# Attention over sorted edges: the chain of running maxima spread over two groups, with the weighing and scoring in other quarters

## What was changed

The carries go from the second quarter to the third, the maxima from the third quarter to the first of the next group. TensorE's third and fourth chain products follow, into the fourth quarter and the next group's second. ScalarE's exponential goes into the next group, ahead of the one-hot rows. VectorE's two weighings, so far in the first and second quarters, go into the third quarter and the first of the next group; its two scorings, so far in the third and fourth, into the second and fourth.

```diff
+        def window_before(t):
+            if t.h % WG != 1:
+                return None
+            w = t.plus(-WG - 1)
+            return w if w.exists() else None
...
                 def period(t):                       # TensorE
-                    w = window_of(t)
+                    w, before = window_of(t), window_before(t)
                     old = t.plus(-LAG - 1)
                     for p in range(SG):
                         sums(old, p)
                         near(t if p < 2 else t.plus(1), (p + 2) % SG)
-                        if w:
-                            chain(t, w, p)
+                        if w and p == 0:
+                            chain(t, w, 0)
+                        if w and p == 1:
+                            chain(t, w, 1)
+                        if w and p == 3:
+                            chain(t, w, 2)
+                        if before and p == 1:
+                            chain(t, before, 3)
...
                 def period(t):                       # ScalarE
                     hot_columns(t.plus(1))
+                    w = window_before(t)
+                    if w:
+                        weights(w)
                     hot_rows(t.plus(-LAG))
                     weight_sums(t.plus(-LAG))
-                    w = window_of(t)
-                    if w:
-                        weights(w)
...
                 def period(t):                       # VectorE
-                    w = window_of(t)
+                    w, before = window_of(t), window_before(t)
                     ready, old = t.plus(-LAG), t.plus(-LAG - 1)
...
                         add(old, p, at)
-                        if p < 2:
-                            weigh(ready, p)
+                        if p == 0:
+                            weigh(old, 1)
+                        elif p == 2:
+                            weigh(ready, 0)
                         else:
-                            score(t, p - 2)
-                        if w and p < 3:
-                            (runs_alone, carries, maxima)[p](w)
+                            score(t, p // 2)
+                        if w and p == 0:
+                            runs_alone(w)
+                        if w and p == 2:
+                            carries(w)
+                        if before and p == 0:
+                            maxima(before)
```

## The computation

```python
q, k, v = (x @ Wq + bq), (x @ Wk + bk), (x @ Wv + bv)        # each (n, 8, 32)
scores = einsum('ehd,ehd->eh', q[src], k[dst]) / sqrt(32)
m = segment_max(scores, dst)
e = exp(scores - m[dst])
z = segment_sum(e, dst)
out = segment_sum(v[src] * (e / max(z[dst], 1e-16))[:, :, None], dst)
```

## Baseline

| | before |
|---|---|
| time, median of 3 (lowest to highest) | 4355.23 us (4340.26 to 4375.52) |
| the profiled execution: its own time, its span | 4378.37 us, 4376.6 us |
| mean granted clock of TensorE, whole span | 0.854 |
| VectorE (DVE) busy, share of the span | 3408.2 us, 78% |
| TensorE (PE) busy | 3123.2 us, 71% |
| ScalarE (ACT) busy | 2197.2 us, 50% |
| GpSimd (POOL) busy | 1963.1 us, 45% |
| DMA, mean over the span | 144 GB/s |

### Profiler output for the unedited kernel

The page is one execution under the profiler, slowest core; times in us unless marked ns, Lnnn a source line. Parts: engine busy times, 40 slices in busy tenths (PEclk is TensorE's granted clock), DMA queues, the critical chain, the costliest instruction groups (busy, mean ns, idle before and its releaser), DMA issues. The chain is left out here.

```text
span 4376.6 us, 55662 instructions
## 1 busy us (share of the span) xinstructions
PE 3123.2 (71%) x12662; PEld 2490.6 (57%) x12662; DVE 3408.2 (78%) x9121; ACT 2197.2 (50%) x5962; POOL 1963.1 (45%) x2404
## 2 busy tenths in 40 slices
PE   3545444667676667667774679888888988898865
PEld 2434333545555455455553557777777777777754
DVE  8999994767777677677776458888888888888877
ACT  3245442434444444344445556665666666666557
POOL 1000004555555555555540066666666666666400
PEclk9767776888888888788887989999999999999988
DMA  2111006656666656566644465555556655656361
GB/s 62 36 52 36 24 12 191 186 179 185 183 191 189 184 176 193 177 189 182 188 149 127 131 181 164 161 164 164 160 162 166 165 164 159 168 164 162 100 128 56
DMA packets 295231, 635.63 MB, mean 145 GB/s; under 512 B 78196, under 2 KB 147122, under 8 KB 294656
## 3 DMA queue, kind: packets, MB, share of 16 engines
q0 software_dynamic: 141312, 463.96, 37.1%
q1 hardware_dynamic: 153602, 168.11, 13.8%
HBM read 587.26 MB, written 44.65 MB: 144 GB/s over the span
## 5 line engine op out<-in xcount | busy, mean ns | idle before, releaser
L2407 POOL DMA_INDIRECT area<-d_xr,col x880 | 897.6, 1020 | 728.5 <-DVE area L2644 277.4
L1970 POOL DMA_INDIRECT low<-d_qv,col x516 | 522.9, 1013 | 418.3 <-DVE at_pv L2140 241.4
L2500 PE MATMUL ms_near_a<-low,ms_hotT 128*128 x1760 | 564.2, 403 | 126.1 <-DVE area L2613 71.6
L2016 PE MATMUL at_out<-at_pv,at_hot 128*128 128x264 f32 x1760 | 586.3, 464 | 29.9 <-DVE area L2182 16.1
L1996 PE MATMUL at_kx<-area,tab_c 128*128 x1760 | 535.1, 435 | 41.3 <-issue 30.6
L2501 PE MATMUL ms_near_c<-tab_c,ms_hotT 128*128 x1760 | 553.8, 397 | 0.0
L1970 POOL DMA_INDIRECT tab_c<-d_qv,col x352 | 355.2, 1009 | 285.5 <-DVE at_pv L2140 175.3
L1996 PEld LDWEIGHTS at_kx<-area,tab_c 128*128 128x128 f32 x1760 | 390.1, 224 | 129.7 <-issue 51.6
L2500 PEld LDWEIGHTS ms_near_a<-low,ms_hotT 128*128 128x128 f32 x1760 | 342.4, 198 | 209.1 <-issue 158.9
L2016 PEld LDWEIGHTS at_out<-at_pv,at_hot 128*128 128x128 f32 x1760 | 375.2, 227 | 111.5 <-issue 27.6
L2520 PE MATMUL ms_out<-ms_more,ms_hot 128*128 128x257 f32 x1408 | 381.8, 396 | 68.4 <-DVE ms_hot L2634 64.3
(11 more groups left out here) (366 smaller groups left out, 6571.8 us busy)
## 6 DMA issues: line engine op xcount, KB each, us to landing
tab_c<-by_dst_marks SPq DMA_DIRECT2D x110, 512.0 KB
ms_near_no<-by_src_near SPq DMA_DIRECT2D x110, 224.0 KB
area<-d_xr,col POOLq DMA_INDIRECT x880
d_qv<-low SPq DMA_DIRECT2D x10, 1120.0 KB, 5.0
low<-d_qv,col POOLq DMA_INDIRECT x528
d_xr<-mid_hm SPq DMA_DIRECT2D x5, 1128.8 KB, 5.9
tab_c<-d_qv,col POOLq DMA_INDIRECT x352
first_x<-in_x_dram SPq DMA_DIRECT2D x5, 1120.0 KB
```

Source lines behind the costliest of these rows:

```text
L1970: pool.indirect_dma_start(out=ring[t.slot][:, k, :], out_offset=None, in_=m.d_qv, in_offset=bass.IndirectOffsetOnAxis(ap=col[:, t.h, k, 0: ...
L2016: last = TE.matmul(out[:, p % 2, 0:AW], hot[:, t.h % 2, j, :], pv[:, t.h % 2, j].rearrange("p h d -> p (h d)"), start=(k == 0), stop=(k == ...
L2407: pool.indirect_dma_start(out=far_rows(t, p)[:, k, :], out_offset=None, in_=m.d_xr, in_offset=bass.IndirectOffsetOnAxis(ap=col[:, t.h, SPA ...
L2500: TE.matmul(near_a[:, (SPAN * p + k) % 4, 0:TW], rows, m.tab_a[:, bass.ds(at, TW)], start=True, stop=True)
```

## Measured

The edit saved 3.1% of the run time.

With the change the kernel takes 4224.21 us (median of 10 runs, 4197.06 to 4230.63); the kernel before, in runs beside it, 4356.83 us (4340.05 to 4375.52). The ratio is 0.9686, interval 0.9661 to 0.9710: 3.1% faster, 132.6 us.

What follows compares the result with a forecast made beforehand. The prediction took VectorE and TensorE waiting for each other in the attention as the bound. Half of 133 us of waits, 66 us, off 4355 us gave about 4290 us, 8 times in 10 between 4180 and 4385.

Steps and rivals of the forecast that it cites:

- VectorE and TensorE were each waiting for the other in the attention, and neither was full: Attention stage: VectorE works 220.79 of 300 us, TensorE 206.10, each waiting for the other in turn.
- VectorE's 133 us of waits: Carries 90.5 us plus reduction before the second scans 42.8 us; should vanish, 133 us being the most counted as gain.
- the 66 us: Gain counted for the attention stage: half of 133 us, as part of the wait moves to the next block addition.
- the ring has the slack for this: Half weighing moved into the next group (1.22 us) releases four gather rows about half a group later; no cost counted.
- TensorE's wait for the shifted scores, 113.9 us: TensorE's last chain step needs the scans of the quarter before, so the 113.9 us largely stays.
- The other side: Lower TensorE clock, and sums waiting about 0.5 us a group for ScalarE's exponential: about 4410 us; slower 0.15.

## Afterwards

### Why the prediction was right in direction and wrong in size

The main cause of the gain is when GpSimd's gathers are issued. A group of edges is worked in four quarters. In the kernel before, the two weighings of a group, which free the ring buffer for the next gathers, stood in neighbouring quarters, so the buffer came free at once and GpSimd issued the gathers of two groups in one run, 13.0 on average. During the second half of such a run TensorE's products are reported late, and VectorE stands: it was idle 53% of the time from a run's ninth gather to its sixteenth and 8% during the first eight. Of the recorded semaphore updates of TensorE 105 of 122 were over 1 us late from the ninth gather on and 4 of 162 during the first four; those of the other engines were never late. The change puts the two weighings half a group apart, the runs shrink to 7.0 gathers, and the stage gets 152.5 us shorter. That the moment of the gathers is enough was shown by the kernel before with nothing altered but two more waits on GpSimd, which split the runs in the same way (6.4 gathers): 4178.98 us, 0.957 of its time, 4.3% faster. With the gathers only started later and the runs left whole the kernel took 1.0216 of its time, so it is the splitting that helps. No run kept the new order of weighing and put the old long runs back, so it is not shown that the order adds nothing of its own.

- That VectorE and TensorE were each waiting for the other in the attention, and neither was full, was right: the change took idle time away, not work (VectorE busy 3408.2 us before, 3405.0 us after).
- The prediction held that VectorE's 133 us of waits at the carries and at the reduction before the second scans would vanish, because their products would now be queued a quarter ahead. This was right as an observation and wrong as a mechanism. They vanish as well (3.6 us left at the carries) with the chain left in its old place and only weighing and scoring moved, which takes 0.960 of the time of before. And with both chain products put back into the quarter in which VectorE needs them the kernel keeps its gain, 0.972 against 0.969, although 57.9 us of waits at the carries return. The chain's place was where the delay was seen, not where it came from. That the 133 us, named as the most, lie beside the measured 132.6 us is chance.
- The step that failed is the sum behind the 66 us: half of the 133 us was counted as returning at the block additions (VectorE adding a block's sums to the accumulator), and the later release of the ring buffer was put at nothing, because "the ring has the slack for this". On balance nothing came back at the additions: their waits fell from 223.6 to 163.8 us. And the term put at nothing was the gain itself: set alone, by the two waits on GpSimd, it took the kernel from 4372.54 us to 4178.98 us on one chip. Measured for the whole change were 132.6 us. The prediction spoke of the half weighing moved into the next group; in fact the first half moved too, by two quarters, and the second by three.
- The slack is not quite there either: VectorE's multiplication now waits 53.5 us for gathered rows, which it did not before.
- That TensorE's wait for the shifted scores, 113.9 us, largely stays came true, 138.8 us, but not for the reason given, that the last chain step needs the scans of the quarter before. With the chain left in place and only weighing and scoring moved that step needs them just the same, and TensorE waited 9.6 us.
- The other side was seen in ScalarE's exponential ahead of the one-hot rows, with about 0.5 us a group or 55 us, and in a lower clock. The exponential comes once for two groups and its two instructions take 0.28 and 0.17 us, so the sum should have been about 25 us. A little of it showed: TensorE's sums waited 19.9 us for ScalarE where they had waited 9.4 us. The clock did not fall: over 300 us of the stage 0.85 was granted, for 0.84 before.
- Spreading the chain, which the change is named for, brings nothing here and seems to cost. On one chip the order of weighing and scoring alone took 4173.22 us, and three kernels that had the chain spread as well took 4224.97 to 4229.35 us; VectorE's additions waited 64.7 us in the first and 151.6 to 160.6 us in the three. The change itself did not run on that chip, and why the spread chain costs was not tried.

What is left open: what in a gather delays the products. It is not the bytes, since gathers of half the bytes left the time at 0.9988. It is hardly the number of DMA packets: those gathers left 114432 packets on their queue over the whole kernel, where the kernel before has 141312, and half as many gathers, with 0.9212 of the time, had 107712. GpSimd's issuing of each gather, and the length of the runs, are left. Open is also whether the products themselves or only their semaphores are late, since the ends of matmuls are modelled in the trace. Length of run alone is not the whole rule: with the weighings in the first and third quarter of the same group the runs stay at 12.9 gathers, and the kernel still takes 0.9765 of the time.

### What to carry to other kernels

Moving an instruction that frees a buffer moves the transfers that wait for the buffer: list what each moved instruction releases, and look at the releasing queue's timeline, before pricing the waits at the place that the change is about. A wait whose releaser is not in the records, and that appears in several unlike instructions of one engine, was here the sign of a common delay outside them. An order on a busy engine can then be tried cheaply by adding waits to the queue alone.

### What the runs showed of the hardware

- TensorE's products can be reported many microseconds behind their records: in the kernel before, one recorded at 1519.77 us had its semaphore raised at 1529.22 us. It goes with long unbroken runs of indirect gathers on GpSimd: between 900 and 2030 us 290 of 674 recorded updates of TensorE's semaphores are over 1 us late, the longest by 11.6 us, and none of VectorE's, ScalarE's or GpSimd's. With half as many gathers, in runs of 3.8, none of TensorE's 814 is late. VectorE's waits at the carries, the reduction before the second scans and the additions come to 7.6 us there, and to 356.9 us in the kernel before.
- Halving the bytes of each gather, 187 to 120 GB/s over 300 us, left the time at 0.9988; halving their number gave 0.9212. The Trainium skill, page "SBUF — State Buffer", section "SBUF: two separate sides", says that engine ports and DMA ports cannot contend. The half-sized gathers agree with it, and so do VectorE's multiplications of gathered rows, whose median is 676 ns before and 676 ns with half the bytes. The late reports of TensorE lie beside that rule: no run here shows a port as their cause.
- The granted clock was higher where TensorE was busier: 0.97 with 243.99 of 300 us busy (half as many gathers), 0.84 with 206.10 (the kernel before), both a mix of the levels 1.2 and 2.4 GHz.
